# TensorE's semaphore increments moved from the last matmul of each piece to a drain behind it

### What does this kernel compute?

```python
h = relu(layernorm(x))
x = x + segment_sum(h[src] * edge_weight[:, None], dst) @ W_neigh + b_neigh + h @ W_self.T
# second layer: the edges' 32 attributes, grouped by their source node
seg_sum, seg_max, cnt = segment_sum(attr, src), segment_max(attr, src), segment_sum(ones, src)
seg_mean = seg_sum / maximum(cnt, 1); seg_max = where(cnt > 0, seg_max, 0)
x = x + relu(concat([seg_sum, seg_max, seg_mean, u[batch]]) @ W1 + b1) @ W2 + b2
```

### What does the change do?

Each `then_inc` on the last matmul of a piece is taken off it, and a drain instruction of TensorE stands behind that matmul and carries the increment. The matmuls, the waits, the semaphores and their counts stay. In the node loop, the functions shared with the early groups are changed too where it calls them; the loop's own lines are not.

```diff
             def operands(g):
@@
-                        last = nc.tensor.matmul(bank[:, P * k:P * k + P], code_h["win"][:, t:t + 1].to_broadcast([P, P]),
+                        nc.tensor.matmul(bank[:, P * k:P * k + P], code_h["win"][:, t:t + 1].to_broadcast([P, P]),
                                                 identh[:, :], start=False, stop=(k == 3))
-                last.then_inc(r["eq"], 1)
+                nc.tensor.drain().then_inc(r["eq"], 1)
...
             def turn(n):
@@
                     for k in range(4):
-                        last = nc.tensor.transpose(hT_of[n % 2][:, P * k:P * k + P],
+                        nc.tensor.transpose(hT_of[n % 2][:, P * k:P * k + P],
                                                    h[n % 2][:, 2 * k:2 * k + 2, :].rearrange("p a c -> p (a c)"), ident[:, :])
-                    last.then_inc(ln["hT_ps"], 1)
+                    nc.tensor.drain().then_inc(ln["hT_ps"], 1)
```

More of the change, by code:

```diff
@@ L437, in count @@
                 for m in range(2):
-                    last = nc.tensor.matmul(t4_ps[:, m, :], w_hi[g % 3][:, 4 * m:4 * m + 4, :].rearrange("p q l -> p (q l)"),
+                    nc.tensor.matmul(t4_ps[:, m, :], w_hi[g % 3][:, 4 * m:4 * m + 4, :].rearrange("p q l -> p (q l)"),
                                             identb[:, :], start=True, stop=True)
-                last.then_inc(r["t"], 1)
+                nc.tensor.drain().then_inc(r["t"], 1)
             def second(g):
@@ L451, in second @@
                 for m in range(2):
-                    last = nc.tensor.matmul(g_ps[:, 4 * m:4 * m + 4, :].rearrange("p q l -> p (q l)"), ohT4[b][:, m, :],
+                    nc.tensor.matmul(g_ps[:, 4 * m:4 * m + 4, :].rearrange("p q l -> p (q l)"), ohT4[b][:, m, :],
                                             begin4[b][:, m, :], start=True, stop=True)
-                last.then_inc(r["look"], 1)
+                nc.tensor.drain().then_inc(r["look"], 1)
             def tally(g):
@@ L458, in tally @@
                 for m in range(2):
-                    last = nc.tensor.matmul(tally_ps, t_hi[g % 2][:, 4 * m:4 * m + 4, :].rearrange("p q l -> p (q l)"),
+                    nc.tensor.matmul(tally_ps, t_hi[g % 2][:, 4 * m:4 * m + 4, :].rearrange("p q l -> p (q l)"),
                                             t_lo[g % 2][:, 4 * m:4 * m + 4, :].rearrange("p q l -> p (q l)"),
                                             start=(g == 0 and m == 0), stop=(g == MG - 1 and m == 1))
-                last.then_inc(hg["used"], 1)
+                nc.tensor.drain().then_inc(hg["used"], 1)
             count(0)
@@ L863, in edge_permuted @@
                     k = 2 * q + s
-                    last = nc.tensor.matmul(pp_of(g)[DE * q:DE * q + DE, SL * s:SL * s + SL], a_in[b][0:SL, k, 0:DE],
+                    nc.tensor.matmul(pp_of(g)[DE * q:DE * q + DE, SL * s:SL * s + SL], a_in[b][0:SL, k, 0:DE],
                                             perm[:, SL * k:SL * k + SL], start=True, stop=True,
                                             tile_position=(0, DE * q))
-            last.then_inc(w["pp"], 1)
+            nc.tensor.drain().then_inc(w["pp"], 1)
         def edge_hidden_half(pe, g, half):
@@ L878, in edge_hidden_half @@
                     q = 2 * half + side
-                    last = nc.tensor.matmul(
+                    nc.tensor.matmul(
                         ps[6 + side][:, 0:2 * SL],
@@ L883, in edge_hidden_half @@
                         start=(j == 0), stop=(j == 2), tile_position=(DE * q, 0))
-            last.then_inc(w["z"], 1)
+            nc.tensor.drain().then_inc(w["z"], 1)
         def edge_outer(pe, g):
@@ L890, in edge_outer @@
             for k in range(GT):
-                last = nc.tensor.matmul(v_of(g)[0:SL, D * k:D * k + D], hid[:, SL * k:SL * k + SL], w2_sb[:, :],
+                nc.tensor.matmul(v_of(g)[0:SL, D * k:D * k + D], hid[:, SL * k:SL * k + SL], w2_sb[:, :],
                                         start=True, stop=True)
-            last.then_inc(w["v_ps"], 1)
+            nc.tensor.drain().then_inc(w["v_ps"], 1)
         def edge_sums(pe, bank, g, opens):
@@ L899, in edge_sums @@
                 for n in range(PARTS):
-                    last = nc.tensor.matmul(bank[:, D * k:D * k + D], sel[pair(g)][:, k, :], v_part[pair(g)][:, k, n, :],
+                    nc.tensor.matmul(bank[:, D * k:D * k + D], sel[pair(g)][:, k, :], v_part[pair(g)][:, k, n, :],
                                             start=(opens and k == 0 and n == 0), stop=(k == GT - 1 and n == PARTS - 1))
-            last.then_inc(w["o_ps"], 1)
+            nc.tensor.drain().then_inc(w["o_ps"], 1)
         def edge_relu_half(act, g, half):
@@ L1520, in project @@
                     for k in range(4):
-                        last = nc.tensor.matmul(bank[:, P * k:P * k + P], hT[n % 2][:, k, :], weights[:, :],
+                        nc.tensor.matmul(bank[:, P * k:P * k + P], hT[n % 2][:, k, :], weights[:, :],
                                                 start=True, stop=True)
-                    last.then_inc(ln["out"], 1)
+                    nc.tensor.drain().then_inc(ln["out"], 1)
                 def step(n):
@@ L1552, in keys_of @@
                         pe.wait_ge(srt["kept"], n - 1)
-                    nc.tensor.matmul(k_ps, kb[:, :, DE], ident[0:SL, 0:SL], start=True, stop=True).then_inc(srt["k_ps"], 1)
+                    nc.tensor.matmul(k_ps, kb[:, :, DE], ident[0:SL, 0:SL], start=True, stop=True)
+                    nc.tensor.drain().then_inc(srt["k_ps"], 1)
                 pe.wait_ge(made["starts"], 1)
@@ L1578, in _ @@
                             pe.wait_ge(srt["kept"], n)
-                        nc.tensor.matmul(z_ps, last_k[:, :], ident[0:SB, 0:SB], start=True, stop=True).then_inc(srt["e_ps"], 1)
+                        nc.tensor.matmul(z_ps, last_k[:, :], ident[0:SB, 0:SB], start=True, stop=True)
+                        nc.tensor.drain().then_inc(srt["e_ps"], 1)
                     if kind == "edge" and g == SORT_AT[0] - 1:
```

### Where does the old version spend its time?

The page is one execution under the profiler, slowest core; times in us unless marked ns, Lnnn a source line. Parts: engine busy times, 40 slices in busy tenths (PEclk is TensorE's granted clock), DMA queues, the critical chain, the costliest instruction groups (busy, mean ns, idle before and its releaser), DMA issues. The chain is left out here.

```text
span 2026.5 us, 39453 instructions
## 1 busy us (share of the span) xinstructions
PE 1157.5 (57%) x13560; PEld 994.3 (49%) x13561; DVE 1295.9 (64%) x3147; ACT 751.2 (37%) x1990; POOL 1087.9 (54%) x1128
## 2 busy tenths in 40 slices
PE   1234554444444532343367566667876999999742
PEld 1124444333333432242256455556765888888732
DVE  4456666566665752475466666656676989998732
ACT  1134555455545641451122222222322554555400
POOL 6665455445554657336666676655103666766433
PEclk9556656666666665575565656556667989998855
DMA  9903333333333332343343444333336999999999
GB/s 273 146 11 72 82 78 78 81 71 76 78 78 76 85 70 56 81 113 74 101 106 99 114 128 107 86 100 93 109 112 130 218 208 214 226 225 201 181 215 170
DMA packets 528890, 244.31 MB, mean 121 GB/s; under 512 B 481437, under 2 KB 494237, under 8 KB 528013
## 3 DMA queue, kind: packets, MB, share of 16 engines
q1 hardware_dynamic: 346366, 139.14, 30.1%
q0 software_dynamic: 152368, 83.25, 26.1%
q10 hardware_dynamic: 29952, 19.34, 3.7%
HBM read 145.80 MB, written 95.67 MB: 119 GB/s over the span
## 5 line engine op out<-in xcount | busy, mean ns | idle before, releaser
L1110 POOL DMA_INDIRECT by_win<-rows,idx_win x391 | 385.4, 986 | 339.0 <-DVE idx_win L369 218.2
L1103 POOL DMA_INDIRECT xg_all<-in_x_dram,src_i x390 | 407.6, 1045 | 278.6 <-DVE xc L1225 165.2
L1521 PE MATMUL ps<-wsT,hT 128*128 128x128 f32 x784 | 169.6, 388 | 181.6 <-DVE arena L1275 103.0
L1721 POOL DMA_DIRECT2D out_dram<-rows x97 | 155.5, 1606 | 180.4 <-ACT rows L1833 126.1
L1521 PEld LDWEIGHTS ps<-wsT,hT 128*128 128x128 f32 x784 | 156.2, 295 | 189.8 <-issue 178.2
L891 PE MATMUL ps<-w_sb,arena 128*96 128x64 f32 x1568 | 194.5, 290 | 29.4 <-ACT arena L909 15.2
L1508 PE MATMUL ps<-ident,h 128*128 128x128 f32 x588 | 144.7, 394 | 111.6 <-ACT h L1630 65.7
L1638 ACT ACTIVATE hT<-ps 128x512 f32<-128x512 f32 x147 | 85.9, 584 | 315.0 <-remote 197.4
L891 PEld LDWEIGHTS ps<-w_sb,arena 128*96 128x96 f32 x1568 | 180.0, 202 | 45.8 <-ACT arena L909 18.1
L1630 ACT ACTIVATE h<-xc,stat 128x64 f32<-128x64 f32 x784 | 196.3, 333 | 0.0
L879 PE MATMUL ps<-arena,w1r 32*128 32x192 f32 x672 | 108.0, 476 | 117.8 <-issue 52.0
(11 more groups left out here) (215 smaller groups left out, 2719.1 us busy)
## 6 DMA issues: line engine op xcount, KB each, us to landing
out_dram<-rows POOLq DMA_DIRECT2D x97, 256.0 KB, 9.8
rows<-flag_d POOLq DMA_DIRECT2D x70, 288.0 KB, 8.7
rows<-message SPq DMA_DIRECT2D x532, 36.4 KB, 4.9
message<-m_row SPq DMA_DIRECT2D x48, 388.0 KB
arena<-in_x_dram SPq DMA_DIRECT2D x70, 256.0 KB
out_dram<-arena SPq DMA_DIRECT2D x70, 256.0 KB
rows<-slot_d POOLq DMA_DIRECT2D x70, 144.0 KB, 6.3
by_win<-zeros ACTq DMA_DIRECT2D x12, 808.5 KB
```

What stands on the lines that cost most here:

```text
L1103: nc.gpsimd.indirect_dma_start(out=xg[g % RX][:, t % GT, :], out_offset=None, in_=x, in_offset=bass.IndirectOffsetOnAxis(ap=(src_i[:, t:t ...
L1110: nc.gpsimd.indirect_dma_start(out=by_win, out_offset=bass.IndirectOffsetOnAxis(ap=idx_win[0:parts, t:t + 1], axis=0), in_=rows[0:parts, t ...
L1521: last = nc.tensor.matmul(bank[:, P * k:P * k + P], hT[n % 2][:, k, :], weights[:, :], start=True, stop=True)
L1721: pool.dma_start(nodes_of(out, g), y[b][:, :, :], accum_op=ALU.add).then_inc(summed_out[b], 16)
```

### How fast was the old version?

| | |
|---|---|
| time, median of 3 | 2046.69 us (2029.55 to 2052.2) |
| time of the profiled execution | 2028.38 us |
| its span | 2026.5 us |
| granted TensorE clock, mean | 0.666 |
| busy: PE, DVE, ACT, POOL | 1157.5, 1295.9, 751.2, 1087.9 us |
| busy of 350 us, 300 to 650 us: PE, DVE, ACT, POOL | 166.1, 222.5, 186.8, 176.4 us |
| busy of 200 us, 1600 to 1800 us (node loop): PE, DVE, ACT, POOL | 190.9, 181.8, 104.4, 132.3 us |

### What did the forecast say?

Ahead of the node loop GpSimd was to become the floor, its 781 indirect DMAs taking about 1,020 us. The sum was 2047 - 190 + 30 = 1887, about 1890 us, with a range from 1730 to 2065 us.

### Faster or slower?

Slower: a run takes 4.1% more time than it did.

The kernel with the drains takes 2121.2 us (median of 10 runs, 2100.14 to 2141.72); the kernel before took 2038.91 us on the same chips (median of 10, 2015.46 to 2054.63). The ratio is 1.0414, with a 95% interval from 1.0362 to 1.0467: 4.1% slower. The spans of the two profiled executions are 2099.4 and 2026.5 us, 72.9 us apart.

A forecast was written before the change was run, and what follows sets the result against it.

The forecast's parts named there:

- The matmuls ran and only the increments hung: Ahead of the node loop: a node step's matmul ended at 794.5 us, but VectorE, waiting only for its increment, resumed 31 us later.
- TensorE had meanwhile run later work: Ahead of the node loop: during VectorE's 31 us wait from 794.5 to 825.25 us, TensorE was said to execute later work.
- They occur only while GpSimd streams indirect DMAs: Ahead of the node loop: long waits for late TensorE increments, 359 us of ScalarE and 151 of VectorE, need indirect DMAs.
- The gain of 190 us: Ahead of the node loop: about half of GpSimd's 383 us of waits for VectorE would go.
- The price in the node loop, 20 to 40 us: In the node loop: about 210 drains at 0.1 to 0.2 us each add this much to the path.
- The price ahead of the loop, said to be inside the halved gain: Ahead of the node loop: about 640 drains at 0.1 to 0.2 us; their path cost was counted within the 190 us.
- The other side, about 2085 us if the increments are late whoever gives them: Whole kernel: increments hang with any carrier or completion is late, leaving only the drains' price; slower by over 1% got 0.22.
- the 2047 us from which the prediction reckoned: Whole kernel: the starting time from which the forecast subtracted 190 us and to which it added 30 us.

### Why was the prediction wrong?

The main cause of the outcome: a drain keeps TensorE's next matmuls from starting until the last are done, and the change puts 854 of them into a kernel whose results TensorE doesn't hand on any earlier for it. In the node loop the next piece started 0.07 to 0.16 us ahead of the last one's recorded end without drains and 0.23 to 0.28 us behind it with them. With a bare drain behind every piece and the increments left on the matmuls the kernel took 2122.02 us, 4.3% over the kernel before, and with the increments moved onto the drains 2121.2 us, 4.1% over it.

**"The matmuls ran and only the increments hung" (wrong, the step that failed).** The prediction read a matmul's recorded end as the end of its work, saw the consumer go on 31 us later, and concluded that the increment was stuck on its way, so that another carrier would free it. No other carrier got out earlier. In the kernel with a bare drain behind every piece, 70 drains ended more than 2 us after the recorded end of the matmuls ahead of them. The matmul's own increment came 0.03 us before the drain's end in the median, and at most 0.72 us before it in nine of ten. So what is late, by up to some 20 us, is TensorE's completion, for which a drain waits as well; whether the writes to PSUM themselves are late or only their acknowledgement stays open. The Trainium skill says of the record, under "Perfetto Trace Analysis", section "Tensor Engine Instruction (MATMUL, LD_WEIGHTS)": TensorE's end time is estimated from the instruction, while the increment is pushed when PSUM has acknowledged the writes. The trace of the changed kernel agrees: the drain behind eight matmuls recorded as 2.05 us long, from 798.74 us on, ended only at 820.24 us.

**"TensorE had meanwhile run later work" (not shown).** That too was read from recorded starts. The profile before had a sign against it near 403 us, where TensorE's matmuls, waiting for nothing, were recorded 0.7 us apart:

```profile
403.57 0.22 PE L426 MATMUL ps<-identh,code_h_win 128*128 128x128 f16 x1 [0.97 <-issue]
404.28 0.38 PE L422 MATMUL ps<-later,identh 128*128 128x512 f16 x1 [0.50 <-issue]
404.99 0.38 PE L426 MATMUL ps<-identh,code_h_win 128*128 128x128 f16 x4 [0.34 <-issue]
```

Then, from 405.01 to 405.27 us, the increments of four pieces came in order, whose recorded ends lay 3.1 to 7.5 us back. TensorE itself was held up there, which increments stuck alone wouldn't explain; a queue of acknowledgements that clears in order isn't ruled out.

**"They occur only while GpSimd streams indirect DMAs" (right).** Behind the last DMA by index, at 1420 us, the kernel before has no such wait. With the gathers turned into plain DMAs of as many rows, every such wait behind the last scatter was gone and the kernel took 1870.96 us, 7.7% less, while those during the scatters, still DMAs by index, stayed. How much of the time gained is the late completions' and how much GpSimd's own shorter work (0.54 us for each plain gather, 0.95 us for each by index) isn't separated. GpSimd had slack in its gathers before, as it waited 165 us for VectorE there.

**The gain of 190 us (wrong).** It rested on the first step. GpSimd's waits for VectorE were to fall from 383 us by half; they are 388 us.

**The price in the node loop, 20 to 40 us (right).** It is 35.8 us, 39.7 us with the drains in the loop alone, and 41.6 us with bare drains. The estimate of 0.1 to 0.2 us for each of some 210 fits: 0.17 to 0.20 us net. The gap on TensorE is larger, about 0.35 us from overlap to gap, but the loop before had idle time of its own to lose. The Trainium skill, under "TensorE: Matmul & The Clock Gate", section "Step-by-step: what each phase is for", says that the emptying of one matmul overlaps the filling of the next; the timelines agree as far as modelled ends can, with the starts ahead of the last piece's recorded end without drains and behind it with them.

**The price ahead of the loop, said to be inside the halved gain (mis-sized).** In the changed kernel's trace the loop starts 37.7 us later. The 357 drains up to the last of GpSimd's scatters cost nothing that shows; from there to the loop two kernels without drains took 780 and 781 us, three with a drain behind each of some 290 pieces 821, 828 and 843, and one with two drains 837. That is 41 to 63 us, 0.14 to 0.21 us for each. As the second drain adds nothing that shows, it isn't a fixed price of a drain; what it is made of there, no run shows.

**The other side, about 2085 us if the increments are late whoever gives them (right in kind, low by 36 us).** It left 38 us for all drains, about the node loop's price alone. The two parts as traced, 36 and 38 us, on the 2047 us from which the prediction reckoned, make 2121 us, but that this is the measured time is luck: on the 2038.91 us that the kernel before takes by ten runs they make 2113, 8 us short. This side was given too little weight, as the prediction had no row that told a late increment from a late completion.

### What carries over to other kernels?

The recorded end of a TensorE instruction isn't its completion. If a consumer starts long after it, first find out whether TensorE's completion is late: a drain behind one piece, looked at for its duration, tells it in one run. A drain as the carrier of an increment bought nothing here, where the matmul's own increment came no later than the drain ended, and cost 0.17 to 0.20 us each in the loop where TensorE is busiest. And where TensorE seems slow for no reason, look at whether GpSimd is issuing DMAs by index at that time.

### What did the runs show of the hardware?

- While GpSimd issues DMAs by index, TensorE's matmuls complete up to about 20 us after their recorded end: a drain behind eight matmuls of 2 us lasted 21.5 us. With the gathers turned into plain DMAs for the same number of rows from the same queue, none of 291 increments behind the scatters came more than 0.08 us after the recorded end, where 35 of 229 had come over 3 us after it; and 49 issues or 391 gave the same time (1873.84 and 1870.96 us). How the one reaches the other stays open, and so does whether the random order of the rows has a part in it.
- In this loop a drain of TensorE costs 0.17 to 0.20 us where it ends an overlap, and TensorE's gap is then 0.23 to 0.28 us; a second drain right behind it costs 0.07 to 0.10 us more.
- A matmul's increment and the end of a drain behind it come 0.03 us apart (median of the 70 late cases, the increment first); in some of these cases it was 0.7 or 1.4 us.
- With a drain behind each piece far fewer increments come late: between 100 and 750 us, 18 of 306 over 3 us after the recorded end, against 116 of 286 without drains. The kernel is 4.3% slower even so.
